# Group norm and attention on one core: a step's values and scores issued ahead of the unit's scores on TensorE

## The diff under test

In even steps TensorE's program issues `values(s - 2)` and `scores(s)` first and `unit_scores(n)` behind them. Odd steps, the instructions themselves, all waits and the programs of the other engines are as before.

```diff
             for g, b, p, t, s, n in steps():
                 has_next, next_but_one = g + 1 < ALL_PAIRS, g + 2 < ALL_PAIRS
-                if t % 2 == 0 and in_units(n):
-                    unit_scores(n)
                 if in_steps(s - 2):
                     values(s - 2)
                 if in_steps(s):
                     scores(s)
+                if t % 2 == 0 and in_units(n):
+                    unit_scores(n)
                 if t % 2 == 0 and in_units(n - TURNED):
                     unit_values(n - TURNED)
```

## The computation

```python
x_norm = group_norm32(x, gamma, beta)                  # x: 16 x 512 x 32 x 32, 32 groups
qkv = jnp.einsum('oc,bchw->bohw', w_qkv, x_norm) + b_qkv[None, :, None, None]
q, k, v = jnp.split(qkv, 3, axis=1)                    # 8 heads of d = 64, n = 1024 positions
attn = jnp.einsum('bhdn,bhdm->bhnm', q, k) * d ** -0.5
attn = jax.nn.softmax(attn, axis=-1)
out = jnp.einsum('bhnm,bhdm->bhdn', attn, v).reshape(b, c, h, w)
proj = jnp.einsum('oc,bchw->bohw', w_proj, out) + b_proj[None, :, None, None]
return x + proj
```

## Baseline

| | |
|---|---|
| time, median of 3 | 3467.61 us (3464.94 to 3468.09) |
| the profiled execution: its time, its span | 3464.76 us, 3463.0 us |
| TensorE busy | 3304.4 us, 95% |
| ScalarE busy | 2775.6 us, 80% |
| GpSimd busy | 2572.0 us, 74% |
| VectorE busy | 2273.3 us, 66% |
| chain that ended last | PE 85%, DVE 10%, issue 2% |
| TensorE busy, 1000 to 2000 us | 983.03 us, granted clock 1.00 |
| VectorE before fmx waits for F | 619.3 us, 405 times |
| first weight load for F in steps 14, 0, 2, 4, 6 of a pair, 8 | 1816.71, 1823.47, 1829.04, 1834.81, 1841.41, 1847.73 us |

### Its profile

One profiled execution on the slowest core, in us unless ns is written; L12 is line 12 of the kernel. 1 busy time (PEld: TensorE's weight loads), 2 busy tenths in 40 slices (PEclk: granted clock), 3 DMA queues, 4 the chain that ended last, 5 costly groups with the idle time before them and its releaser, 6 DMA issues.

```text
span 3463.0 us, 100951 instructions
## 1 busy us (share of the span) xinstructions
PE 3304.4 (95%) x40720; PEld 2028.0 (59%) x40720; DVE 2273.3 (66%) x3988; ACT 2775.6 (80%) x4101; POOL 2572.0 (74%) x2236
## 2 busy tenths in 40 slices
PE   3899999999999999999999999999999999999997
PEld 2555566566566566565566566566566566566564
DVE  7676675766666676675766666676675766665552
ACT  4688878888888888878888788888888888788785
POOL 5477777777777777777777777777777777777775
PEclk7999999999999999999999999999999999999999
DMA  3487877878787887887877788787877877887784
GB/s 106 97 152 132 162 142 158 160 142 166 144 156 153 147 160 146 161 146 157 158 147 158 149 157 152 148 160 145 162 148 150 163 148 158 147 143 143 145 144 111
DMA packets 1342929, 512.91 MB, mean 148 GB/s; under 512 B 1242368, under 2 KB 1291520, under 8 KB 1342464
## 3 DMA queue, kind: packets, MB, share of 16 engines
q1 hardware_dynamic: 1342464, 506.45, 76.2%
HBM read 69.74 MB, written 33.55 MB: 30 GB/s over the span
## 4 chain that ended last, share of the span: by engine, by line
PE 85%; DVE 10%; issue 2%; ACT 1%; POOL 1%; SPq 0%; DMA 0%; DVEq 0%; ACTq 0%; POOLq 0%
PE G L451 17%; PE F L530 12%; PE G L579 9%; PE G L481 8%; PE M L493 7%; PE O L536 7%; PE O L538 6%; PE O L537 6%; PE S L510 6%; PE S L511 6%; DVE mx L960 2%; DVE fmx L950 1%; DVE xh L924 1%; DVE yb L1005 1%; DVE bnst L863 1%
## 5 line engine op out<-in xcount | busy, mean ns | idle before, releaser
L1270 POOL TENSOR_TENSOR flo<-f,fhi 128x512 f16<-128x512 f32 x1024 | 1185.6, 1179 | 492.9 <-ACT f L770 490.1
L1263 POOL TENSOR_TENSOR plo<-p,phi 128x512 f16<-128x512 f32 x1024 | 1211.1, 1183 | 335.1 <-ACT p L759 333.9
L950 DVE TENSOR_REDUCE fmx<-F 128x1 f32<-128x1024 f32 x512 | 625.5, 1222 | 620.1 <-PE F L530 619.3
L960 DVE TENSOR_REDUCE mx<-M 128x1 f32<-128x512 f32 x1016 | 698.6, 688 | 385.2 <-PE M L493 383.9
L759 ACT ACTIVATE phi<-S 128x512 f16<-128x512 f32 x1024 | 621.3, 607 | 342.7 <-PE S L511 342.5
L451 PE MATMUL G<-xh,wT 128*128 128x512 f16 x3072 | 749.7, 381 | 5.4 <-DVE xh L924 5.4
L759 ACT ACTIVATE p<-S 128x512 f32<-128x512 f32 x1024 | 623.7, 609 | 0.0
L768 ACT ACTIVATE fhi<-F,fbias 128x1024 f16<-128x1024 f32 x512 | 572.6, 1118 | 28.5 <-DVE fbias L952 28.3
L770 ACT ACTIVATE f<-F,fbias 128x1024 f32<-128x1024 f32 x512 | 576.2, 1125 | 0.0
L530 PE MATMUL F<-qk 128*128 128x512 f16 x2048 | 526.4, 380 | 6.6 <-ACT f L770 6.4
L536 PE MATMUL O<-vb,phi 128*128 128x65 f16 x4096 | 477.1, 194 | 6.9 <-POOL plo L1263 6.3
(11 more groups left out here) (113 smaller groups left out, 5429.9 us busy)
## 6 DMA issues: line engine op xcount, KB each, us to landing
xin<-in_x_dram SPq DMA_DIRECT2D x64, 512.0 KB, 4.2
qk<-qkhi SPq DMA_DIRECT2D x256, 128.0 KB, 3.0
qk<-qkhi SPq DMA_DIRECT2D x512, 64.0 KB, 2.1
yb<-in_x_dram SPq DMA_DIRECT2D x60, 512.0 KB, 3.7
out_dram<-yb SPq DMA_DIRECT2D x60, 512.0 KB, 2.9
qk<-qklo SPq DMA_DIRECT2D x128, 128.0 KB, 2.8
qk<-qklo SPq DMA_DIRECT2D x256, 64.0 KB, 2.2
fhiT<-fhi SPq DMA_TRANSPOSE x512, 3.2
```

The costliest lines, as they stand in the source:

```text
L950: nc.vector.tensor_reduce(fmx[:, n % 2:n % 2 + 1], F[:, :], AX.X, ALU.max, negate=True).then_inc(f_max, 1)
L960: nc.vector.reduce_max(mx2[:, t, half:half + 1], bank[:, :], AX.X).then_inc(reduced, 1)
L1263: nc.gpsimd.tensor_tensor(plo[:, s % 2, :], p32[:, s % 2, :], phi[:, s % 2, :], ALU.subtract).then_inc(plo_done, 1)
L1270: lo = nc.gpsimd.tensor_tensor(flo[:, n % 2, cols], f32[:, cols], fhi[:, n % 2, cols], ALU.subtract)
```

## Forecast, written ahead of the run

The prediction took TensorE, busy 983 us of 1000 in the middle, as the bound. Its terms, 1.8 and 2.1 us a pair, sum to 3.9 us, 63 times: 246 us, giving 3714 us; it predicted 3710 us, range 3590 to 3780.

## Timing with the edit

The kernel now needs 4.4% more time.

The kernel with the change took 3619.86 us (median of 4 runs, 3618.32 to 3625.75); the kernel before took 3467.76 us beside it. The ratio is 1.0444, with a 95% interval of 1.0431 to 1.0457: 152 us slower. The profiled execution took 3618.57 us, with a span of 3616.9 us and a mean granted clock of 0.988; before it was 0.990. That is 0.2% of difference beside 4.4% of time, so the clock is not the reason.

A forecast was written before the change was run, and what follows sets the result against it.

The forecast's parts named there:

- The lower half of the range: Both waits of TensorE overlap or are absorbed by later slack, so the loss is half of 246 us.
- First term: Steps 8, 10, 12 and 14: TensorE waits some 0.48 us longer for VectorE's maxima of M, 1.8 us a pair.
- Second term: Steps 0 to 6: scores wait for the odd step's exponentials to free S, a 6.58 us loop costing 2.1 us a pair.
- The strongest way to the other side: Earlier scores feed ScalarE, losses fall into TensorE's existing waits, M-maxima waits shrink: about 3440 us; chance of faster 0.04.

## Afterwards

### Why the prediction was right, and which of its sizes was off

The names used here: TensorE writes a step's scores to the bank S, the unit's scores to F and the score tiles for the next pair to M; values go to the bank O. VectorE takes the maxima of F (fmx), makes the shift from them (fbias) and takes the maxima of M (mx). ScalarE makes the exponentials phi and p of S, then fhi and f of F.

**The direction and the place were right.** The prediction said that TensorE bounds the kernel, so that it gains only by waiting less and any new wait adds to the end, and forecast 3710 us with a range of 3590 to 3780 us. The measured 3619.86 us lie in the range, 90 us below the likeliest case. The lower half of the range stood for two waits that overlap or are absorbed by later slack. They did not overlap: with the change in steps 0 to 6 alone the kernel lost 48 us, with the change in steps 8 to 14 alone 103 us, 151 us together. The loss was smaller because both waits were sized too large. That the time lies in the range is thus in part luck. The main cause of the loss is that the unit's scores come 0.80 us later in every even step, while two things still hang on VectorE's maxima of them: the maxima of the M tile behind them on VectorE, and, through ScalarE, the exponentials that free S, for which the step's scores now wait ahead of the next unit's scores. With half of the columns of F left out of VectorE's reduction, which took it from 1.22 to 0.69 us, the same order took 3471.41 us instead of 3619.86 us, while the old order with that cut took 3447.07 us instead of 3467.89 us: the distance between the two orders fell from 152 to 24 us, so 128 of the 152 us come through that chain.

**First term, the maxima of M: right in kind, somewhat too large.** TensorE writes the second M tile of an even step only when VectorE has the maxima of the first. The prediction took 1.8 us a pair, 113 us, for this wait, from 0.80 us of lateness less 0.32 us of idle time of VectorE, four times. With the change in steps 8 to 14 alone the kernel lost 103 us, and these rounds lost 1.58 us a pair. But part of that is another wait: TensorE's loads waited 83.9 us longer for the M maxima, and 23.4 us for `on`, the outputs that VectorE takes out of bank O. So the term as it was meant is about 84 us. In a single step 14 the wait went from 0.41 to 0.80 us, 0.39 us and not 0.48. The idle 0.32 us, counted from the end of the shift's row, was too small a slack: mx can start before that row ends. It started 0.48 us behind the start of fbias before and 0.07 us behind it after, so the slack was 0.41 us, and 0.80 less 0.41 is the 0.39 us measured.

**Second term, the loop through S: right in kind, nearly three times too large.** This is the step of the prediction that was off the most. The loop runs from the scores of an even step over the unit's scores, their maxima and exponentials to the exponentials of the odd step, which free bank S for the next scores. The prediction put it at 6.58 us and its cost at 2.1 us a pair, 132 us. The loop turned out at 6.11 us, and with the change in steps 0 to 6 alone the kernel lost 48 us; the rounds of two steps that begin with steps 0 and 2 lost 0.32 and 0.40 us. Two pieces of the 6.58 us were wrong:

- The time from F's first load to the end of p was read as 6.14 us in the kernel before. In that order ScalarE still did the exponentials of the same step's S when the shift of F was ready, so the interval held a wait for ScalarE. Before, fhi started 3.04 us behind F's first load (1832.08 less 1829.04); after, 2.72 us (1902.48 less 1899.76), with ScalarE idle ahead of it. The interval shrank by 0.33 us, to 5.81 us.
- From the first load of the scores to that of F 0.44 us were taken; it is 0.25 us. (Between their first matmuls it is 0.44 us.)

The rows of the kernel before, on which the first point rests (VectorE and ScalarE, step 2):

```profile
1831.58 0.15 DVE L952 TENSOR_SCALAR fbias<-fmx 128x1 f32<-128x1 f32 x1
...
1831.11 0.60 ACT L759 ACTIVATE phi<-S 128x512 f16<-128x512 f32 x1 [0.24 <-PE S L511]
1831.61 0.59 ACT L759 ACTIVATE p<-S 128x512 f32<-128x512 f32 x1
1832.08 1.12 ACT L768 ACTIVATE fhi<-F,fbias 128x1024 f16<-128x1024 f32 x1
```

Together the two pieces are 0.52 us, less the 0.05 us from the end of p to the next scores, which the sum had left out: 0.47 us, from 6.58 to 6.11. The loop stands only a little above the rounds of 5.57 and 5.77 us, and so half a microsecond was more than half of its cost: by these rounds a loop of 6.11 us costs 0.88 us a pair, and 0.72 us were measured.

**A third wait was missed.** Values of step 12 were covered by the 0.86 us of the unit's scores until VectorE had emptied bank O. With values alone ahead of the unit's scores the kernel took 3478.31 us, 12 us more. Of the three waits this one grew most, from nothing to 23.2 us; the one for S rose by 7.3 us and the one for the M maxima fell. The prediction had no term for it. It stands in only one round of eight, and it makes good a part of what the first term lacked.

**The losses are thresholds, not a rate.** With values alone ahead, F comes 0.36 us late, and with the scores alone 0.44 us. If lateness cost in proportion, these would have lost 68 and 84 us; they lost 12 and 63 us, and the wait for the M maxima did not rise by more than 5.4 us in either. VectorE's slack of about 0.4 us takes either delay, but not both. The 63 us of the scores alone are mostly the loop, which exists as soon as the scores stand ahead of the unit's scores: rounds 0 and 2 were 6.12 and 6.34 us there instead of 5.80 and 5.88, which is 48 us over 62 pairs. Of the remaining 15 us some 12 lie in the first and the last pair, outside this count.

**The strongest way to the other side did not happen.** Keeping ScalarE fed was real: its wait for S fell by 275 us. It had no worth, since ScalarE then waited 450 us longer for the shift of F, and TensorE had nothing to gain from an earlier S except in the places where it already waited for it, 2.1 us in all. The 55 us of waits for the M maxima that this case counted on were those of the matmuls' row (54.9 us); the weight loads' row has 194.0 us, and it rose.

The busy share hides much of this. TensorE's busy time rose from 3304.4 to 3360.2 us with the same 40720 matmuls, and its share fell by two points only, while the span grew by 154 us; so 56 us of the growth are booked as work. The rows of the weight loads show more of the waits: that for the M maxima grew by 83.9 us there and by 61.8 us in the matmuls' row. But they do not add up to the loss either. The three that grew make 157 us and the two that shrank take 24 us off, beside 152 us; that the three alone come so near is chance. The Trainium skill, Trainium Kernel Development and Optimization, Performance Expectations, calls matmul busy time a bad metric for how close a kernel is to its roofline, because matmuls are pipelined, and names the busy share of the weight loads as one of two good ones. The trace agrees: the weight loads' own busy time hardly moved (2028.0 and 2041.8 us), and their share fell from 59% to 56%.

The first and the third wait rest on engines that take their instructions strictly in order: in one step 14 of the kernel after, the matmul into M ended by its row at 1895.00 us (1894.62 us, 0.38 us long), and VectorE, which was then at the maxima of F, took the shift at 1895.35 us and M only at 1895.42 us. The Trainium skill, PSUM — Partial Sum Buffer, Engine vs sequencer instructions, states that VectorE's and ScalarE's queues are strictly first in, first out. The trace agrees, with mx 0.07 us behind the start of fbias.

### What to carry to other kernels

Before moving a block of a saturated engine, list what hangs on each of the two things exchanged, on every engine, and compare the delay with the slack at each place: here 0.8 us met slacks of about 0.4 us and cost 84 us, while half of the delay cost next to nothing there. Look for loops that the new order closes through a single buffer. Here the scores of a step wait for exponentials that ScalarE does behind those of the last unit; once these scores stand ahead of the next unit's scores, every round waits for the one before. When such a loop is added up from the trace of the old order, take the waits out of its intervals first, since an interval holds the time that the old order spent waiting for something else (0.33 us of 6.14 us here, two thirds of the error in the loop).

### What the runs showed of the hardware

The two reductions of float32 tiles in PSUM took 1.22 us for 1024 columns and 0.69 us for 512 columns, so some 0.16 us of each doesn't go with the columns (2 x 0.69 - 1.22, an estimate that takes the rest as proportional to them). Behind another VectorE instruction the next one can start before the profile lets the first end: mx started 0.07 us after the start of an fbias of 0.15 us. Rows that stand back to back overlapped by 0.08 us there and by 0.10 us between fhi and f on ScalarE. An idle time in brackets, counted from a row's end, is therefore smaller than the slack that can be used: 0.32 us beside 0.41 us in step 14.
